# Cross-attention with 1601 keys: two segments share a key tile, and key 1600 is handled apart

### What does this kernel compute?

```python
q = (lat @ Wq).reshape(b, n, H, D).transpose(0, 2, 1, 3)          # n = 2048, H = 16, D = 64
kv = ctx @ Wkv                                                     # 1601 rows
k, v = jnp.split(kv, 2, axis=-1)
attn = jnp.einsum('bhnd,bhsd->bhns', q, k) * scale
attn = jnp.clip(attn, -11.0, 11.0)
attn = jax.nn.softmax(attn, axis=-1)
out = jnp.einsum('bhns,bhsd->bhnd', attn, v)
x = x + jnp.tanh(g_xattn[0]) * (out.transpose(0, 2, 1, 3).reshape(b, n, INNER) @ Wo + bo)
x = x + jnp.tanh(g_ffn[0]) * ffn_ref(_layernorm(x, axis=-1), ...)
```

### What was edited?

The 32 segments are taken in twos. Each walks through its 12 full tiles, and the even one has a thirteenth tile that holds keys 1536 to 1599 of both: rows 0 to 63 belong to the even segment, rows 64 to 127 to the odd one. Two segments have 25 tiles together. The odd segment's share of that tile's values goes to a PSUM bank of the jobs, is copied to oT by ScalarE, and VectorE joins the three parts.

Key 1600 is taken out of the tiles. One job multiplies its context row by all of Wkv; its keys, spread by a transfer, are multiplied into Wq by VectorE and summed per head to a 256x16 matrix; a second job multiplies the latents by that matrix, which gives key 1600's scores of all heads. Their exps go through DRAM and come back as rows spread over partitions (ebc), as pieces for the denominators (el_spread) and as columns for the last segment (el_cols). VectorE adds exp times value to the output of each segment (add_last_key), ahead of the scaling.

```diff
+FULL = S // P
+HALF = P // 2
+KEYS = FULL * P + HALF
+def steps_of(t):
+    return FULL + (t + 1) % 2
+def tiles_to(t, st=0):
+    return (2 * FULL + 1) * (t // 2) + (FULL + 1) * (t % 2) + st
...
-                (7, ("k", 1, 0)), (9, ("lT", 3, 0)), (10, ("lT", 3, 1)), (11, ("v", 1, 0))]
-    jobs = []
+                (7, ("k", 1, 0)), (8, ("kvl",)), (9, ("lT", 3, 0)), (10, ("lT", 3, 1)), (11, ("v", 1, 0)), (FULL, ("m", 1))]
+    jobs = [(0, ("el",))] if t == 2 else []
...
+    if t % 2 == 0:
+        jobs += [(FULL, ("m", t + 1))]
...
+            for k in range(KT):
+                sp.dma_start(wkv_all[k], Wkv[P * k:P * k + P, :]).then_inc(in_wkv, 16)
+            sp.dma_start(wq_all[:, :, :], Wq.rearrange("(k p) n -> p k n", k=KT)).then_inc(in_wq, 16)
...
+            def load_last_key(t, j):
+                p, b = ORDER[t]
+                sp.wait_ge(wl_mult, KT)
+                for h in range(2):
+                    sp.dma_start(ebc[DH * h:DH * h + DH, j, :],
+                                 el_rows[b, 2 * p + h:2 * p + h + 1, :].to_broadcast([DH, NB])).then_inc(ebc_landed, 16)
...
+            def shared_out(t):
+                key = ("m", t)
+                await_job(act, key)
+                if t >= 4:
+                    await_job(act, ("y", t - 4, 1))
+                nc.scalar.copy(oT[:, t % 4, :], ps_m[:, bank_of(key), :]).then_inc(job_taken[bank_of(key)], 1)
...
-                    if st == 1 and t0 >= 1:
+                    if st == 1 and t0 % 2 == 1:
+                        shared_out(t0)
                         half_out(seg, t0 - 1)
...
+            def add_shared(t):
+                even = t - t % 2
+                rows = slice(HALF * (t % 2), HALF * (t % 2) + HALF)
+                dve.wait_ge(summed, sums_to(t, 1 if t % 2 else FULL - 1))
+                dve.wait_ge(clip_done, tiles_to(even, FULL + 1))
+                a = acc[rows, t % 3, :, :]
+                dve.tensor_tensor(a, a, e_buf[rows, tiles_to(even, FULL) % E_BUFS, :, :], ALU.add).then_inc(summed, 1)
+            def w_last_key(k):
+                dve.wait_ge(klb_landed, 16)
+                dve.wait_ge(in_wq, 16)
+                dve.tensor_tensor(wq_all[:, k, :], wq_all[:, k, :], ebc[:, :, :].rearrange("p a n -> p (a n)"), ALU.mult).then_inc(wl_mult, 1)
+            def w_last_key_sum(k):
+                dve.wait_ge(wl_mult, k + 1)
+                dve.tensor_reduce(wl[:, k, 0:H], wq_all[:, k, :].rearrange("p (h d) -> p h d", d=DH), AX_X, ALU.add).then_inc(wl_done, 1)
...
             def invert_spread(i):
...
+                dve.wait_ge(el_spread_landed, 8 * rows_turned(i + 1))
                 rows = 2 * QB * len(DENS[i])
+                dve.tensor_tensor(den_spread[0:rows, :], den_spread[0:rows, :], el_spread[0:rows, :], ALU.add).then_inc(den_whole, 1)
+                dve.wait_ge(den_whole, i + 1)
                 dve.reciprocal(inv_spread[0:rows, :], den_spread[0:rows, :]).then_inc(inv_done, 1)
+            def add_last_key(t, j):
...
+                dve.wait_ge(ebc_landed, 32 * (t + 1))
+                dve.wait_ge(o_out, t + 1) if t < SEGS - 1 else await_taken(dve, ("m", t))
+                dve.scalar_tensor_tensor(out=oT[:, t % 4, :], in0=ebc[:, j, :], scalar=vl[:, p:p + 1], in1=oT[:, t % 4, :],
+                                         op0=ALU.mult, op1=ALU.add).then_inc(o_fixed, 1)
...
+            def join_part(t):
...
+                dve.tensor_tensor(oT[:, t % 4, :], ps_o[:, 0, :], oT[:, t % 4, :], ALU.add).then_inc(o_part, 1)
...
+                    if st == 1 and t0 >= 2 and t0 % 2 == 0:
+                        join_part(t0 - 1)
...
+                    if st == 10 and turn_in(t0) is not None:
+                        for j, t in enumerate(DENS[turn_in(t0)]):
+                            add_last_key(t, j)
...
                     if st == 11 and turn_in(t0) is not None:
                         for t in DENS[turn_in(t0)]:
                             scale_out(seg, t)
+                    if t0 == 1 and st in (2, 3):
+                        w_last_key(st - 2)
+                    if t0 == 1 and st in (4, 5):
+                        w_last_key_sum(st - 4)
+                    if t0 == 2 and st == 2:
+                        clip_last_key()
...
+                    if st == 2 and t0 % 2:
+                        add_shared(t0)
...
+            def kvl_job():
...
+                for k in range(KT):
+                    for n in range(4):
+                        ins = pe.matmul(bank[QB * n:QB * n + QB, :], ctxT[:, k, CTXW - 1:CTXW].to_broadcast([P, QB]),
+                                        wkv_all[k][:, NB * n:NB * n + NB], start=(k == 0), stop=(k == KT - 1))
...
+            def el_job():
...
+                for k in range(KT):
+                    for b in range(NBS):
+                        ins = pe.matmul(bank[QB * b:QB * b + QB, :], wl[:, k, :], latT[:, k, b * NB:(b + 1) * NB],
+                                        start=(k == 0), stop=(k == KT - 1))
...
+            def shared_values(t):
+                g, key = tiles_to(t, FULL), ("m", t + 1)
+                bank = bank_free(key)
...
+                rows = slice(HALF, P)
+                for h in range(2):
+                    ins = pe.matmul(bank[DH * h:DH * h + DH, :], vb[rows, pairs[1] % 2, FULL, DH * h:DH * h + DH],
+                                    e_buf[rows, g % E_BUFS, h, :], start=True, stop=True)
+                ins.then_inc(job_ready[bank_of(key)], 1)
+                rows = slice(0, HALF)
+                for h in range(2):
+                    ins = pe.matmul(ps_o[DH * h:DH * h + DH, 0, :], vb[rows, pairs[0] % 2, FULL, DH * h:DH * h + DH],
+                                    e_buf[rows, g % E_BUFS, h, :], start=False, stop=True)
                 ins.then_inc(pv_done, 1)
```

More of the change, by code:

```diff
@@ L26 @@
 SLAST = S - (ST - 1) * P
+FULL = S // P
+HALF = P // 2
+KEYS = FULL * P + HALF
+CTXW = KEYS + HALF + 1
 SB = -(-S // NB)
@@ L174, in attention_ffn @@
         fst = sb("fst", [P, 5, 32])
+        with ExitStack() as early:
+            wkv_even = sb("wkv_even", [P, 2 * H * DH], stack=early)
         wdT = sb("wdT", [P, 2, FT, DM], F32R)
         with ExitStack() as early:
-            ctxT = sb("ctxT", [P, KT, S], stack=early)
+            ctxT = sb("ctxT", [P, KT, CTXW], stack=early)
+            wkv_odd = sb("wkv_odd", [P, 2 * H * DH], stack=early)
         wgu = sb("wgu", [P, 2, 2, KT, FF], F32R)
@@ L186, in attention_ffn @@
             qb = sb("qb", [P, 2, NB], stack=att)
-            kb = [sb(name, [P, ST * P], stack=att) for name in ("kb_even", "kb_odd")]
+            kb = [sb(name, [P, KEYS], stack=att) for name in ("kb_even", "kb_odd")]
             e_buf = sb("e_buf", [P, E_BUFS, 2, NB], stack=att)
@@ L348, in turn_denominator @@
                 segs = DENS[i]
-                await_taken(sp, ("den", segs[0]))
                 if i:
                     sp.wait_ge(inv_done, i)
+                    sp.wait_ge(o_fixed, segs[0])
+                for j, t in enumerate(segs):
+                    p, b = ORDER[t]
+                    load_last_key(t, j)
+                    sp.dma_start(el_spread[2 * QB * j:2 * QB * j + 2 * QB, :],
+                                 el_rows[b, 2 * p:2 * p + 2, :].rearrange("c (p e) -> (c p) e", p=QB)).then_inc(el_spread_landed, 16)
+                if segs[-1] == SEGS - 2:
+                    load_last_key(SEGS - 1, 1)
+                await_taken(sp, ("den", segs[0]))
                 rows = 2 * len(segs)
@@ L364, in run @@
             def run(seg):
+                if seg.t0 == 0:
+                    turn_last_key_weights()
+                if seg.t0 == 2:
+                    store_last_key()
                 if seg.t0 == NBS:
@@ L457, in v_take @@
                 else:
-                    if p < 2:
-                        act.wait_ge(padded, 3)
-                    nc.scalar.copy(vb[0:SLAST, p % 2, ST - 1, :], ps_m[0:SLAST, bank_of(key), 0:P]).then_inc(job_taken[bank_of(key)], 1)
+                    nc.scalar.copy(vb[:, p % 2, FULL, :], ps_m[:, bank_of(key), 0:P]).then_inc(job_taken[bank_of(key)], 1)
             for b in range(SB):
                 for k in range(KT):
-                    take_T(("cT", b, k), ctxT, 2, cols_of(b))
+                    take_T(("cT", b, k), ctxT, 2, min(NB, CTXW - b * NB))
             for k in range(KT):
@@ new lines, in kvl_take, with el_take @@
+            def kvl_take():
+                key = ("kvl",)
+                await_job(act, key)
+                nc.scalar.copy(el_one[:, :], ps_m[:, bank_of(key), :]).then_inc(job_taken[bank_of(key)], 1)
+            def el_take():
+                key = ("el",)
+                await_job(act, key)
+                act.wait_ge(kvl_stored, 64)
+                nc.scalar.activation(el_one[:, :], ps_m[:, bank_of(key), :], ACT.Exp,
+                                     scale=float(DH) ** -0.5).then_inc(job_taken[bank_of(key)], 1)
@@ L499, in run @@
             def run(seg):
                 t0 = seg.t0
```

(114 more changed lines are left out.)

131 lines of the change are left out of this document (95 added, 36 removed).

### What did one profiled run look like?

How to read it: one execution, slowest core, us unless ns; L and a number is a source line. 1 busy time by engine, 2 the same in 40 slices (tenths; PEclk the granted TensorE clock), 3 DMA queues, 4 the chain that set the end, 5 groups by cost and what they waited for, 6 DMA issues and landing times.

```text
span 1176.1 us, 20635 instructions
## 1 busy us (share of the span) xinstructions
PE 1097.8 (93%) x8548; PEld 506.4 (43%) x8548; DVE 973.2 (83%) x1324; ACT 621.3 (53%) x719; POOL 29.6 (3%) x41
## 2 busy tenths in 40 slices
PE   3999999999999999999999999999999998999049
PEld 2443344434443444344434443444333332787049
DVE  7467978797879788988989888987888899849996
ACT  3555555555555555555555555555555555449652
POOL 1200000000000000000000000000000000003200
PEclk9999999999999999999999999999999999999579
DMA  5000300010001000100010001000000000000002
GB/s 168 1 1 2 117 1 20 1 37 2 20 1 37 1 20 2 37 1 20 1 37 1 20 1 38 1 20 1 19 10 11 11 11 10 1 1 1 0 1 72
DMA packets 27324, 22.24 MB, mean 19 GB/s; under 512 B 8477, under 2 KB 23006, under 8 KB 27230
## 3 DMA queue, kind: packets, MB, share of 16 engines
q1 hardware_dynamic: 27230, 20.92, 5.9%
HBM read 18.55 MB, written 2.22 MB: 18 GB/s over the span
## 4 chain that ended last, share of the span: by engine, by line
PE 83%; DVE 8%; ACT 5%; issue 4%; DMA 1%; SPq 0%; POOL 0%; POOLq 0%; DVEq 0%; ACTq 0%
PE ps L1106 29%; PE ps L1090 28%; PE ps L991 5%; PE ps L1042 4%; PE ps L999 4%; PE ps L1008 4%; PE ps L1206 3%; PE ps L1251 3%; DVE acc L750 2%; PE ps L1019 1%; DVE gt L918 1%; ACT z L580 1%; ACT z L582 1%; PE ps L980 1%; DVE e_buf L794 1%
## 5 line engine op out<-in xcount | busy, mean ns | idle before, releaser
L510 ACT ACTIVATE e_buf<-ps 128x1024 f32<-128x1024 f32 x416 | 426.4, 1025 | 311.6 <-PE ps L1090 311.6
L1106 PE MATMUL ps<-e_buf,vb 64*64 64x512 f32 x3328 | 435.6, 593 | 4.4 <-DVE e_buf L794 4.2
L750 DVE TENSOR_TENSOR acc<-acc,e_buf 128x1024 f32<-128x1024 f32 (+1 forms) x352 | 427.6, 1215 | 0.0
L794 DVE TENSOR_SCALAR e_buf<-e_buf 128x1024 f32<-128x1024 f32 x416 | 283.6, 682 | 100.6 <-ACT e_buf L510 100.3
L1106 PEld LDWEIGHTS ps<-e_buf,vb 64*64 64x64 f32 x3328 | 119.9, 133 | 243.0 <-issue 211.0
L1090 PE MATMUL ps<-qb,kb_even 64*64 64x512 f32 x1664 | 215.9, 589 | 1.3 <-ACT e_buf L510 1.3
L1090 PE MATMUL ps<-qb,kb_odd 64*64 64x512 f32 x1664 | 216.0, 589 | 0.0
L1090 PEld LDWEIGHTS ps<-qb,kb_even 64*64 64x64 f32 x1664 | 63.6, 133 | 115.2 <-issue 113.6
L1090 PEld LDWEIGHTS ps<-qb,kb_odd 64*64 64x64 f32 x1664 | 63.8, 133 | 114.7 <-issue 114.4
L786 DVE TENSOR_TENSOR xacc<-ps,xacc 128x512 f32<-128x512 f32 x60 | 41.4, 691 | 56.3 <-PE ps L1042 56.3
L1206 PE MATMUL ps<-hT,wgu 128*128 128x512 f32 x288 | 67.7, 396 | 0.1
(11 more groups left out here) (122 smaller groups left out, 627.8 us busy)
## 6 DMA issues: line engine op xcount, KB each, us to landing
rden<-inv_rows SPq DMA_DIRECT2D x62, 128.0 KB, 2.9
xacc<-in_x_dram SPq DMA_DIRECT2D x4, 512.0 KB, 8.0
wst<-in_L_xattn_Wkv_dram SPq DMA_DIRECT2D x16, 128.0 KB, 2.7
out_dram<-z SPq DMA_DIRECT2D x7, 256.0 KB, 2.2
e_buf<-in_ctx_dram SPq DMA_DIRECT2D x3, 512.0 KB, 4.7
wst<-in_L_xattn_Wq_dram SPq DMA_DIRECT2D x8, 128.0 KB, 2.8
wo_raw<-in_L_xattn_Wo_dram SPq DMA_DIRECT2D x8, 128.0 KB, 3.3
den_spread<-den_row SPq DMA_DIRECT2D x62, 2.0 KB, 1.7
```

Source lines behind the costliest of these rows:

```text
L510: nc.scalar.activation(e_buf[:, g % E_BUFS, :, :], sc[:, g % 2, :, :], ACT.Exp, scale=float(DH) ** -0.5).then_inc(exp_done, 1)
L750: dve.tensor_tensor(acc[0:r, t0 % 3, :, :], a, e_buf[0:r, (ST * t0 + st) % E_BUFS, :, :], ALU.add).then_inc(summed, 1)
L794: dve.tensor_scalar(tile, tile, EXP_LO, EXP_HI, ALU.max, ALU.min).then_inc(clip_done, 1)
L1106: ins = pe.matmul(ps_o[DH * h:DH * h + DH, half, :], vb[rows, p % 2, st, DH * h:DH * h + DH], e_buf[rows, g % E_BUFS, h, :], start=(st == ...
```

### How long did it take before?

| | |
|---|---|
| median of three runs | 1179.05 us |
| profiled execution, its own time | 1177.91 us |
| span of the profile | 1176.1 us |
| TensorE (PE) busy | 1097.8 us, 93% |
| VectorE (DVE) busy | 973.2 us, 83% |
| ScalarE (ACT) busy | 621.3 us, 53% |
| mean granted TensorE clock | 0.983 |
| chain that ended last, by engine | PE 83%, DVE 8%, ACT 5%, issue 4%, DMA 1% |
| chain, by line | values L1106 29%, scores L1090 28% |

### What happened to the run time?

Run time went up by 0.63%.

The changed kernel takes 1187.58 us (median of five runs, 1185.84 to 1188.53) against 1179.94 us before: a ratio of 1.0063 (95% interval 1.0051 to 1.0076). It is slower, by 7.6 us between the medians, although it runs 16 tiles fewer.

What follows compares the result with a forecast made beforehand. TensorE was taken to set the pace in the steady attention stage, with VectorE close behind. 1179 - 27.5 + 3.4 + 20 + 4 + 3 + 2 = 1184 us, lowered to 1182 us; range 1164 to 1195 us.

Steps and rivals of the forecast that it cites:

- The sum in it: Whole kernel: 1179 us less 27.5 for the tiles, plus 3.4, 20, 4, 3 and 2, gives 1184 us.
- The main cause: Ends of segments that turn denominators: two additions use up VectorE's margin of about 1.1 us before the scalings start.
- The size per turn: Each double turn: 1.7 us lost, 1.6 us more than before; about 20 us over 13 double turns.
- The two new jobs on TensorE: TensorE's path: two added jobs, each two groups of 512-column matmuls side by side, cost about 3.4 us.
- the passes over Wq in segment 1: VectorE in segment 1: four passes over Wq, with little slack behind them, cost 3 us.
- The last segments: Near the end, VectorE busy 56.56 of 60 us: extra operations of five single turns and the join cost perhaps 4 us.
- the second copy on ScalarE: Start of odd segments: the copy delays the exp and the key copy, costing 2 us.
- the final rounding: Whole kernel: 1184 us taken as 1182 us, because the estimates on VectorE are at their upper end.
- The fast case of the prediction: VectorE's margin larger or additions in idle time: half of 20 us and most small terms absent, 1163 us; faster 0.36.

### Why was the prediction nearly right?

The prediction said 1182 us in a range of 1164 to 1195, slower with a chance of 0.50. Measured: 1187.58 us. The sum in it came to 1184 us, 5 us above the kernel before, and was then lowered by 2 us. From the first values to the last join the attention took 963.42 us in the profile, against 958.47: 5.0 us more. That the sum meets this figure is in part luck, as its terms miss on both sides, as told below. The other 2.6 us of the 7.6 between the medians lie outside that stretch.

**The main cause, as forecast.** The change saves 16 tiles of 1.72 us on TensorE, 27.5 us, and loses more than that, 32.5 us in the attention, most of it to late VectorE work. In the kernel before, TensorE had the highest occupancy, but VectorE had only some 1.1 us of margin left ahead of the clip at the end of a segment that turns denominators, and the two scalings of 1.28 us already used it up. The change puts two additions, which take 1.41 us together, one tile ahead of them. TensorE then waits twice for a clip (1.13 and 1.94 us in front of the weight loads, 0.81 us once before). Moving the additions to tile 2 of the segment, where VectorE waits for TensorE, and leaving all other work in place brought 1172.48 us: 15.1 us less, and 0.51% under the kernel before. Operations of the same length placed there in the kernel before, with nothing else of the change, cost 20.1 us, 19.5 of them in the attention. So the place of the additions turns a gain into a loss. Even with the additions at tile 2 the attention is only 7.4 us shorter than before (951.08 us), so some 20 of the 27.5 us are still lost: to the first turn, whose additions did not move, and to the terms below.

**The size per turn.** Forecast: 1.6 us more lost per double turn, that is, in each even segment that turns the denominators of two segments, from the two additions (1.3 us) and a small addition ahead of the reciprocal (0.2 us) that together use up VectorE's margin. Over the eleven pairs of segments from 4 to 25, in which one tile of 1.72 us is saved, the time falls by 0.10 us a pair (1.13 us in all), so 1.62 us are lost per pair. At the end of one such segment the two late values lose 1.70 us, against 0.10 us before; 1.33 us of it go when the additions are moved, and 0.27 us more than before stay. The small addition took 0.17 us; it was not tested alone. The size was right, and with it the about 20 us for 13 turns (13 x 1.62 = 21).

**The two new jobs on TensorE.** Forecast: 3.4 us for the product of key 1600's context row with Wkv and that of the latents with the matrix made from its keys. The first goes from 68.17 to 70.02 us of the timeline and the second from 110.80 to 112.66: 1.85 and 1.86 us, 3.7 together.

**A term too large: the passes over Wq in segment 1.** Forecast: 3 us for the four operations by which VectorE multiplies key 1600's keys into Wq and sums them (the sums are L885). The segment is 2.20 us longer with a tile less, so 3.9 us were lost between its joins. But the second new job, 1.86 us, stands ahead of the join that ends this stretch (L1273, then L939) and is counted above. That leaves 2.1 us for the passes. The rows agree: values (L1313) start at 94.74, 97.38 and 100.24, steps of 2.64 and 2.86 us in place of 1.72, behind two waits for clips.

```profile
95.51 1.21 DVE L885 TENSOR_REDUCE wl<-wq_all 128x16 f32<-128x1024 f32 x1
...
98.38 1.21 DVE L885 TENSOR_REDUCE wl<-wq_all 128x16 f32<-128x1024 f32 x1
...
97.38 1.09 PE L1313 MATMUL ps<-e_buf,vb 64*64 64x512 f32 x8 [0.74 <-DVE e_buf L959]
...
100.24 1.09 PE L1313 MATMUL ps<-e_buf,vb 64*64 64x512 f32 x8 [0.92 <-DVE e_buf L959]
...
110.80 1.92 PE L1273 MATMUL ps<-latT,wl 128*32 128x512 f32 x16
...
112.86 0.68 DVE L939 TENSOR_TENSOR oT<-ps,oT 128x512 f32<-128x512 f32 x1
```

**The last segments.** Forecast: 4 us for the extra VectorE operations of the five single turns and of the join, beside the double turn in segment 26. Segments 26 to 31 took 1.1 us longer with three tiles (5.2 us) less: 6.3 us lost, 4.7 once 1.6 us are put down to that turn.

**A step that missed: the second copy on ScalarE.** The prediction charged 2 us for ScalarE's second copy at the start of odd segments, that of the shared tile's values, as delaying the exp and the key copy that the query job waits for. The copy is there (0.59 us), but where the key job is short it is 2.39 us from the last scores to the query job, against 2.29 us before, and the weights of that job wait 0.43 us for the key copy, against 0.46 us. That is 0.1 us in each of six such segments, 0.6 us and not 2: the copy hardly delays the key copy. In the other odd segments from 5 to 25, cut at the key jobs, the time falls by 1.72 us, the whole tile.

**A step that missed: the final rounding.** The sum was lowered from 1184 to 1182 us because the terms on VectorE were thought to be at their upper end. Together they were not: 20, 4 and 3 us were forecast for the turns, the end and Wq, 27 us, and 21, 4.7 and 2.1 us were measured, 27.8 us. Only the term for Wq was too large. The unlowered sum would have been closer. The fast case of the prediction, 1163 us, is not what its own terms give: half of the 20 us and none of the small ones make 1165 us.

**A cost without a term: the clock at the end of the attention.** In the changed kernel the values of the last two tiles wait 0.79 and 2.05 us for their clips, as two additions of the last key stand ahead of the last clip there too; before, 0.72 and 1.25 us. Then TensorE's granted clock was 0.50, the 1.2 GHz level, for 3.41 us, and the eight matmuls of the output projection that follow took 3.16 us. In the kernel before it stayed at 1.00, the 2.4 GHz level, and they took 1.99 us. Two rows of before (L1106 the values, L1051 the projection), then three of after (L1313 and L1234):

```profile
999.38 1.09 PE L1106 MATMUL ps<-e_buf,vb 64*64 64x512 f32 x8 [1.25 <-DVE e_buf L794]
1000.39 1.99 PE L1051 MATMUL ps<-wo_g,oT 128*128 128x256 f32 x8
...
1007.45 1.33 PE L1313 MATMUL ps<-e_buf,vb 64*64 64x512 f32 x8 [2.05 <-DVE e_buf L959]
1009.19 3.16 PE L1234 MATMUL ps<-wo_g,oT 128*128 128x256 f32 x8 [0.41 <-DVE oT L922]
...
1008.17:1011.58 3.41, 3.00 (x10) 1.94 (x7) 3.38 (x6) 0.00 (x0) 0.00 (x0) 0.50 0.00 0
```

A run of the changed kernel that only issues the loads for key 1600 later (1186.0 us) has the same waits and shows the same fall, for 6.8 us; so does the kernel before with the added operations, with waits of 1.38 and 1.25 us. The run with the additions at tile 2, with waits of 0.79 and 1.39 us, does not show it. What follows the last join took 174.89, 176.37 and 177.16 us in the three profiles with the fall, 174.47 and 173.96 us in the two without. So a part of the 2.6 us outside the attention lies here; how much is not separated, and no run tests what makes the clock fall.

Two rules of the Trainium skill bear on this. The page "Perfetto Trace Analysis", section "Identifying the Most-Contended Engine", says to find the engine with the highest occupancy and to optimise it first, and that the busy share of TensorE's matmuls is not a good measure of how close a kernel is to its limit; it takes the matmul FLOPs and the busy share of the weight loads instead. Here the matmuls had the highest busy share (93%), VectorE had 83% and the weight loads 43%; the matmuls' busy time fell by 14.2 us, VectorE's rose by 29.4 us, and the kernel became slower. So the first rule, taken by the share of matmuls, did not name the engine whose relief shortens this kernel; with the share of weight loads in its place VectorE would have come first. The page "VectorE: DVE Perf Modes", section "Mode 2×_2P — use both read ports for one tensor", says that an operation with a single source tensor in SBUF can use both read ports and one with two tensors cannot. The trace agrees in the times: the clip of 1024 columns takes 0.683 us, the sum of two tensors of 1024 columns 1.217 us. The addition of the last key has two tensors, and takes 0.745 us for 512 columns.

### What carries over to other kernels?

Where a second engine needs nearly as long per tile as the first (here VectorE's clip and sum start every 1.74 us and TensorE's tiles every 1.72 us), read its margin tile by tile, and not its busy share: here it is full after each stretch in which VectorE waits and falls with every extra operation until the next. Look for such a stretch before you give that engine more work. In this kernel two additions of 1.41 us together cost 1.3 us per turn at tile 10; at tile 2 that was won back, except for about 0.5 us where other work already fills part of the same idle time. The share of an engine in the chain that ended last is no measure of this: with the additions at tile 2 VectorE's share rose from 26% to 37%, and the kernel was the fastest of all.

### What was not expected of the hardware?

The start can differ by 4 us where its code is the same. In the profiled execution of the changed kernel the first values started at 47.49 us; with only the later additions moved, which leaves the start as it is, they started at 43.56 us, and with only the loads for key 1600 issued later at 43.57 us. In the slow one the first transposes began at 18.26 us instead of 16.85 and 16.93, and the query job and the first key matmuls ran in part at the lower clock: windows of that execution at the first matmuls, at the query job and just behind it:

```profile
18.26:27.84 9.58, 7.70 (x36) 5.88 (x37) 9.41 (x41) 6.89 (x10) 0.00 (x0) 0.86 1.05 394
27.84:31.39 3.55, 3.55 (x4) 1.49 (x5) 1.71 (x10) 0.00 (x0) 1.35 (x3) 0.50 0.08 32
31.39:33.40 2.01, 2.01 (x6) 0.91 (x5) 0.00 (x0) 0.59 (x1) 2.01 (x5) 0.86 0.00 0
```

and the same query job in the run with the moved additions:

```profile
25.95:27.74 1.79, 1.79 (x5) 0.83 (x5) 1.48 (x10) 0.00 (x0) 0.00 (x0) 1.00 0.60 240
```

The granted clock was 0.50 of full speed, the 1.2 GHz level, in the stretch from 27.84 to 31.39, and 1.00, the 2.4 GHz level, in the other run; the same query job took 3.55 and 1.79 us. Ahead of it TensorE had done the same transposes, in the slow execution from 18.26 us on and at 0.86 on average, in the other from 16.85 us on. What made the clock fall in the one and not in the other these runs don't show. A difference of some microseconds at the start of a single profile is no evidence of what a change did there.
